# Taking out 45 products of the identity with itself in a vision-tower kernel on one core

## The chip, the cores and the metric

The kernel runs on one core of one Trainium2 chip. The metric is the device time of one execution in microseconds (us), taken as the median of several runs. The engines are TensorE (PE; its weight loads are shown as PEld), VectorE (DVE), ScalarE (ACT), GpSimd (POOL) and SyncE (SP), which issues the DMAs.

## The reference, cut to what matters

64 images give 49 tokens each, of 256 features. The tower embeds patches, adds an attention of 16 heads, and adds a mixture of eight experts with a choice of tokens by expert:

```python
h = tok(x, W, b)
h = h + attn(layernorm(h), w_qkv, w_proj, b_proj)
h = h + ffn(layernorm(h), Wr, Wqkv, Wo)

def ffn(X, Wr, Wqkv, Wo):            # per image: E = 8 experts, k = 6 tokens each
    logits = sigmoid(einsum('bth,eh->bte', X, Wr))
    topk_vals, topk_I = top_k(logits.transpose(0, 2, 1), k)
    Xg = take_along_axis(X, topk_I.reshape(B, E * k)[:, :, None], axis=1)
    Q, K, V = split(einsum('beki,eij->bekj', Xg, Wqkv), 3)
    Q, K = rope(Q, topk_I), rope(K, topk_I)
    scores = where(topk_I[..., :, None] >= topk_I[..., None, :], Q @ K.T / sqrt(128), -inf)
    AV = softmax(scores) @ V * topk_vals[..., None]
    return zeros.at[idx_flat].add(AV @ Wo)
```

## The kernel before, in words

The images are taken in 32 pairs of 98 tokens. Everything stays in SBUF from the patches to the output. The work is four blocks, one after the other, each with a program for every engine; an engine enters the next block when all have left the one before. The order of each engine's work is written out by hand, and the engines meet by semaphores.

- `build_attention` embeds, attends and projects all 32 pairs, in a loop over pairs with the engines at different pairs. It fills `h_all` (the residual) and `xn2_all` (the second layer norm), and `logits` (the router's). It ends at about 334 us.
- `build_routing` picks the tokens. ScalarE and VectorE make the gates (line 877 is the last step), TensorE transposes them (line 823), and VectorE finds the six largest of each image and expert in a chain of small steps that ends in `code_rows` (line 915). TensorE transposes the code (line 829), VectorE copies it (line 917) and compares it with the slot numbers in four parts (`chosen`, line 921). Then TensorE gathers tokens by products: for each of 8 quads of pairs, `gather(q)` multiplies `xn2_all` by `chosen` (line 841: 8 calls, 96 columns, 128-column weights) and a table of rotations by `chosen` (line 845: one call, 384 columns). An fp32 product is two instructions in the trace, so a quad is 16 instructions of line 841 and 2 of line 845. ScalarE and VectorE copy each quad out in two parts, high and low (lines 869, 930 and 933). Two sets of PSUM banks alternate. Meanwhile SyncE loads the first experts' weights, and ScalarE and GpSimd split them.
- `build_experts` runs the eight experts in a pipeline of ten steps. In step t TensorE does `queries_keys` of expert t (line 1049, three passes in fp32r), `transpose_attention` of t - 2 (line 1036, after the softmax on VectorE that ends with line 1190), `scores` of t - 1 (line 1071), `attend` of t - 2 (line 1080), `values` of t (line 1061) and `project` of t - 2 (line 1089). The rotation is done on VectorE (lines 1160, 1150) and GpSimd (line 1203). Steps 8 and 9 have no new expert: step 9 has only the transposes, the attention and the projection of the last one.
- `build_scatter` puts the experts' rows back to tokens. For each of 32 pairs TensorE does three transposes (lines 1267 and 1269), ScalarE copies them (line 1283), TensorE multiplies (line 1259), and VectorE adds `h_all` (line 1303). Lines 1292 and 1294 on VectorE fetch the rows of the next quad of pairs. SyncE stores a quad at a time.

`keep_clock_up` (line 80) issues products of the 128 x 128 fp32 identity with itself into a PSUM bank whose content is not used. It is called at five places, all on TensorE:

- in routing, 20 products between the transposes of the gates and the wait for the code (line 826);
- in routing, 6 products after the transposes of the code, before the first gather (line 832);
- in routing, 8 products after the last gather (line 851);
- in experts, 8 products at the end of step 8 (line 1107), ahead of the last expert's `transpose_attention`;
- in scatter, 3 products ahead of the first transposes (line 1274).

No other engine waits for any of them.

Of the kernel before, what the change touches and what calls it, by code (L numbers as in the profile page):

```python
# [12 lines left out]
P = 128  # L13
# [19 lines left out]
E, HP, SLOTS = 8, 128, 6  # L33
# [11 lines left out]
C_ID = 0  # L45
# [27 lines left out]
def three_passes(w, x):  # L73

    return ((w[0], x[0]), (w[1], x[0]), (w[0], x[1]))


def keep_clock_up(nc, consts, bank, count):  # L80

    ident = consts[:, C_ID:C_ID + P]
    for _ in range(count):
        nc.tensor.matmul(bank[:, 0:P], ident, ident, start=True, stop=True)  # L84


def exists(u, n):
# [683 lines left out]
def build_routing(nc, io, logits, xn2_all, consts, expert_weights, chosen_gate, slot_parts, slot_angles):  # L771
# [5 lines left out]
    with ExitStack() as ctx:  # L777
# [40 lines left out]
        @block.tensor  # L818
        def _(pe):
            ident = consts[:, C_ID:C_ID + P]  # L820
            pe.wait_ge(r_gate, 1)
            for h in range(HALVES):
                last = nc.tensor.transpose(p_rows[:, h * TOK:(h + 1) * TOK],
                                           gates[0:TOK, h * HALF * E:(h + 1) * HALF * E], ident[0:TOK, 0:TOK])
            last.then_inc(r_rowsT, 1)
            keep_clock_up(nc, consts, banks[0][0], 20)
            pe.wait_ge(r_code, 1)
            for h in range(HALVES):
                last = nc.tensor.transpose(p_cols[0:TOK, h * P:(h + 1) * P],
                                           code_rows[:, h * TOK:(h + 1) * TOK], ident)  # L830
            last.then_inc(r_codeT, 1)
            keep_clock_up(nc, consts, banks[0][0], 6)

            def gather(q):

                pe.wait_ge(r_chosen, q // (NQ // PARTS) + 1)
                wait(pe, g_dve, (q - 1) * (DC + 1))
                for n in range(QUAD):
                    for c in range(DC):
                        row = (q * QUAD + n) * D + c * P  # L840
                        nc.tensor.matmul(banks[q % 2][c][:, n * E * PS:(n + 1) * E * PS],
                                         xn2_all[0:TOK, row:row + P],
                                         chosen[0:TOK, q * QC + n * E * PS:q * QC + (n + 1) * E * PS],
                                         start=True, stop=True)
                nc.tensor.matmul(banks[q % 2][DC][:, 0:QC], consts[0:TOK, C_ROT:C_ROT + P],
                                 chosen[0:TOK, q * QC:(q + 1) * QC], start=True, stop=True).then_inc(g_mm, 1)

            for q in range(NQ):
                gather(q)

            keep_clock_up(nc, consts, p_rows, 8)

        def by_expert(dst, base, q, dtype=None):

# [129 lines left out]
def build_experts(nc, io, consts, weights, slot_parts, slot_angles, slot_out):  # L984

    with ExitStack() as ctx:
# [41 lines left out]
        @block.tensor  # L1028
        def _(pe):
            ident = consts[:, C_ID:C_ID + P]  # L1030

            def transpose_attention(u):
                wait(pe, d_norm, u + 1)
                wait(pe, a_aT, u)
                for g in range(NG):
                    last = nc.tensor.transpose(p_aT[0:GS, g * GS:(g + 1) * GS],
                                               a_e[:, g * GS:(g + 1) * GS], ident[0:GS, 0:GS])
                last.then_inc(m_aT, 1)

            def queries_keys(u, j):  # L1040
                wait(pe, weights.high_made, u + 1)
                wait(pe, weights.low_made, u + 1)
                wait(pe, a_rest, u)
                wait(pe, d_turn, 2 * u)
                wait(pe, d_rope, 2 * u)
                for k in range(2):
                    for n, (w, x) in enumerate(three_passes((weights.high[j], weights.low[j]), slot_parts)):
                        for c in range(DC):
                            last = nc.tensor.matmul(p_qk[:, k * 512:k * 512 + NS],
                                                    w[:, c * 3 * HP + k * HP:c * 3 * HP + (k + 1) * HP],  # L1050
                                                    x[:, (c * E + u) * NS:(c * E + u + 1) * NS],
                                                    start=n == 0 and c == 0, stop=n == 2 and c == DC - 1)
                last.then_inc(m_qk, 1)

            def values(u, j):
                wait(pe, a_v, u)
                for g in range(NG):
                    for n, (w, x) in enumerate(three_passes((weights.high[j], weights.low[j]), slot_parts)):
                        for c in range(DC):
                            x0 = (c * E + u) * NS + g * GS  # L1060
                            last = nc.tensor.matmul(p_v[0:GS, g * HP:(g + 1) * HP], x[:, x0:x0 + GS],
                                                    w[:, c * 3 * HP + 2 * HP:(c + 1) * 3 * HP],
                                                    start=n == 0 and c == 0, stop=n == 2 and c == DC - 1)
                last.then_inc(m_v, 1)

            def scores(u, j):
                wait(pe, g_s, u + 1)
                wait(pe, a_rest, u + 1)
                wait(pe, d_mask, u)
                for g in range(NG):  # L1070
                    last = nc.tensor.matmul(p_s[0:GS, g * GS:(g + 1) * GS], qk[j][:, g * GS:(g + 1) * GS],
                                            qk[j][:, NS + g * GS:NS + (g + 1) * GS], start=True, stop=True)
                last.then_inc(m_s, 1)

            def attend(u):
                wait(pe, a_aT, u + 1)
                wait(pe, a_v, u + 1)
                wait(pe, a_av, u)
                for g in range(NG):
                    last = nc.tensor.matmul(p_av[:, g * GS:(g + 1) * GS], v[u % 4][:, g * HP:(g + 1) * HP],  # L1080
                                            aT[:, g * GS:(g + 1) * GS], start=True, stop=True)
                last.then_inc(m_av, 1)

            def project(u):
                wait(pe, a_av, u + 1)
                wait(pe, weights.out_in[u % 4], 16 * (u // 4 + 1))
                wait(pe, a_o, DC * u)
                for c in range(DC):
                    last = nc.tensor.matmul(p_o[:, c * 512:c * 512 + NS], wo_e[u % 4][:, c * P:(c + 1) * P],
                                            avT[:], start=True, stop=True)  # L1090
                last.then_inc(m_o, 1)

            def step(t, j):
                if exists(t, E):
                    queries_keys(t, j)
                if exists(t - 2, E):
                    transpose_attention(t - 2)
                if exists(t - 1, E):
                    scores(t - 1, 1 - j)
                if exists(t - 2, E):  # L1100
                    attend(t - 2)
                if exists(t, E):
                    values(t, j)
                if exists(t - 2, E):
                    project(t - 2)
                if t == E:
                    keep_clock_up(nc, consts, p_qk, 8)

            run(pe, step)

        def leave(copy, u, c):
# [95 lines left out]
def build_scatter(nc, io, consts, h_all, slot_out, chosen_gate):  # L1207

    with ExitStack() as ctx:
# [42 lines left out]
        @block.tensor  # L1252
        def _(pe):
            ident = consts[:, C_ID:C_ID + P]

            def scatter(u, k):
                wait(pe, c_back, u + 1)
                wait(pe, c_fin, u - 1)
                nc.tensor.matmul(p_f[k % 2][0:TOK, 0:D], back[k % 2][:, DC * P:], back[k % 2][:, 0:D],  # L1259
                                 start=True, stop=True).then_inc(c_mm, 1)  # L1260

            def body(q, j, k, u):
                if k == 0:
                    wait(pe, c_in, (q + 1) * 2)
                wait(pe, c_back, u - 1)
                for c in range(DC):
                    nc.tensor.transpose(p_t[k % 2][0:ES, c * P:(c + 1) * P],  # L1267
                                        outs[j][:, (k * DC + c) * ES:(k * DC + c + 1) * ES], ident)
                nc.tensor.transpose(p_t[k % 2][0:ES, DC * P:DC * P + TOK], gts[j][0:TOK, k * ES:(k + 1) * ES],  # L1269
                                    ident[0:TOK, 0:TOK]).then_inc(c_T, 1)  # L1270
                if not (isinstance(u, int) and u == 0):
                    scatter(u - 1, k - 1)

            keep_clock_up(nc, consts, p_f[0], 3)
            quads(pe, body)
            scatter(PAIRS - 1, QUAD - 1)

# [113 lines left out]
```

## Time and profile before

| what | value |
|---|---|
| median of 3 runs | 473.64 us (472.51 to 479.23) |
| the profiled execution's own time | 473.99 us |
| its span, first to last instruction | 472.2 us |
| mean granted TensorE clock | 0.969 of full |
| TensorE busy | 421.4 us (89%), 4750 instructions |
| TensorE weight loads | 360.2 us (76%) |
| VectorE busy | 314.5 us (67%) |
| ScalarE busy | 206.4 us (44%) |
| GpSimd busy | 296.2 us (63%) |

The span leaves out 1.8 us that lie around the instructions. Durations come from this one execution. A busy TensorE is not TensorE at its peak: its instructions are pipelined and overlap, so the distance from start to start tells more than the duration of one. In a timeline row the first number is the start from the span's beginning, the second the time that the merged instructions took; in brackets stands how long the engine was idle before, and what released it. The granted clock is a share of full speed: 1.00 is 2.4 GHz, 0.50 is 1.2 GHz.

### The profile page before, as it was taken

The page shows a single profiled execution, that of the slowest core. Times are in us where ns is not written, and L with a number is a line of the kernel's source. Part 1 is how long each engine was busy: PE and PEld are TensorE (multiplying, and loading weights), DVE is VectorE, ACT ScalarE, POOL GpSimd, SP SyncE. Part 2 cuts the span into 40 slices and gives each one's busy share as a digit, 9 for nine tenths or more (in the row PEclk, how much of TensorE's full clock was granted, in tenths as well). Part 3 has the DMA queues.
Part 4 walks back from the last instruction along what each step waited for, and adds up shares of the span by engine and source line. Part 5 has one row for each costly group of instructions (what it writes and reads, how often), then busy time and mean ns, then how long its engine had stood idle before and what let it go on. Part 6 is the DMA issues. An engine that isn't in the chain of part 4 may idle for free. (4 is left out here: it accounts for less than half of the span.)

```text
span 472.2 us, 12498 instructions
## 1 busy us (share of the span) xinstructions
PE 421.4 (89%) x4750; PEld 360.2 (76%) x4750; DVE 314.5 (67%) x700; ACT 206.4 (44%) x537; POOL 296.2 (63%) x259
## 2 busy tenths in 40 slices
PE   4896789999999899999999988998699889997896
PEld 3786677888788788788788867676598879885674
DVE  3775376677477667676577577696576588893474
ACT  4335226436435635444534634643123355643453
POOL 7785179799979979979979948744150444521000
PEclk9998799999999999999999999999599999999799
DMA  7431000101101100111000000000200312200134
GB/s 237 162 104 28 26 27 28 53 20 29 35 27 28 52 29 28 36 44 28 27 28 1 3 2 1 3 3 0 90 0 1 93 46 76 58 1 0 35 112 126
DMA packets 13302, 20.40 MB, mean 43 GB/s; under 512 B 1152, under 2 KB 8768, under 8 KB 13248
## 3 DMA queue, kind: packets, MB, share of 16 engines
q1 hardware_dynamic: 13248, 19.64, 14.1%
q8 instruction: 38, 0.62, 0.6%
q14 instruction: 16, 0.13, 0.1%
HBM read 16.43 MB, written 3.21 MB: 42 GB/s over the span
## 5 line engine op out<-in xcount | busy, mean ns | idle before, releaser
L695 POOL TENSOR_SCALAR k_blocks<-k_turned,consts 128x784 f32<-128x784 f32 x28 | 63.2, 2261 | 0.0
L515 ACT COPY probsT<-p_pT 128x392 f32<-128x392 f32 x64 | 28.0, 488 | 50.4 <-PE p_pT L277 50.4
L726 POOL TENSOR_SCALAR xn<-h_all,moments,rstd 98x256 f32<-98x256 f32 x32 | 39.7, 1239 | 3.4
L764 POOL TENSOR_SCALAR xn_all<-h_all,moments,rstd 98x256 f32<-98x256 f32 x32 | 39.2, 1226 | 3.4
L761 POOL TENSOR_TENSOR rstd<-var_eps,minus_half 98x1 f32<-98x1 f32 x32 | 18.1, 566 | 36.5 <-DVE var_eps L662 36.4
L586 DVE TENSOR_TENSOR turn_cos<-p_s,consts 128x784 f32<-128x784 f32 x16 | 15.6, 974 | 34.7 <-PE p_s L302 34.7
L633 DVE TENSOR_REDUCE row_max<-p_s 128x16 f32<-128x784 f32 x32 | 31.1, 973 | 11.2 <-PE p_s L259 10.5
L689 POOL TENSOR_TENSOR patch_lo<-patches,patch_hi 128x588 fp32r<-128x588 f32 x22 | 32.0, 1456 | 8.8 <-ACT patch_hi L454 8.8
L337 PE MATMUL p_s<-w_tok_hi,patch_hi 128*98 128x256 f32 x192 | 31.2, 299 | 6.8 <-ACT w_tok_hi L479 6.8
L470 ACT COPY v_blocks<-p_s 49x128 f32<-49x128 f32 x128 | 33.2, 259 | 8.6 <-PE p_s L315 5.9
L522 ACT ACTIVATE probs<-scores 128x392 f32<-128x392 f32 x64 | 30.9, 531 | 11.1 <-DVE scores L638 11.1
L277 PE MATMUL p_pT<-consts,probs 128*128 128x128 f32 x256 | 34.9, 279 | 0.0
L277 PEld LDWEIGHTS p_pT<-consts,probs 128*128 128x128 f32 x256 | 27.4, 141 | 9.2 <-issue 9.2
L638 DVE TENSOR_TENSOR scores<-p_s,row_max 128x392 f32<-128x392 f32 x64 | 33.2, 560 | 1.1
L286 PE MATMUL p_mix<-w_proj,attnT 128*98 128x256 f32 x128 | 33.0, 380 | 0.7 <-ACT xn2T L543 0.6
L577 DVE TENSOR_TENSOR xnT_lo<-p_pT,xnT_hi 128x196 fp32r<-128x196 f32 x32 | 11.2, 350 | 32.6 <-ACT xnT_hi L461 32.6
L1203 POOL TENSOR_TENSOR qk<-straight,turned 64x768 f32<-64x768 f32 x8 | 14.6, 1824 | 26.0 <-issue 18.1
L668 DVE TENSOR_REDUCE row_sum<-probs 128x16 f32<-128x784 f32 x32 | 30.7, 959 | 0.0
L337 PEld LDWEIGHTS p_s<-w_tok_hi,patch_hi 128*98 128x98 f32 x192 | 24.7, 172 | 7.3 <-issue 5.9
L259 PE MATMUL p_s<-k_blocks,q_turned 32*49 32x196 f32 x1024 | 29.0, 334 | 0.0
L337 PE MATMUL p_s<-w_tok_hi,patch_lo 128*98 128x256 f32 x192 | 28.7, 286 | 0.2 <-DVE patch_lo L553 0.2
L337 PE MATMUL p_s<-w_tok_lo,patch_hi 128*98 128x256 f32 x192 | 28.5, 285 | 0.0
(159 smaller groups left out, 1141.7 us busy)
## 6 DMA issues: line engine op xcount, KB each, us to landing
patches<-in_patchesT SPq DMA_DIRECT2D x27, 294.0 KB, 2.8
out_rows<-final SPq DMA_DIRECT2D x8, 392.0 KB
w_e<-in_L_ffn_Wqkv SPq DMA_DIRECT2D x8, 384.0 KB, 3.5
k_blocks<-in_patchesT SPq DMA_DIRECT2D x5, 294.0 KB, 7.4
wo_e<-in_L_ffn_Wo SPq DMA_DIRECT2D x8, 128.0 KB, 2.6
k_blocks<-in_L_tok_W SPq DMA_DIRECT2D x2, 384.0 KB, 4.5
k_blocks<-in_L_attn_w_qkv SPq DMA_DIRECT2D x1, 768.0 KB, 8.9
consts<-in_consts SPq DMA_DIRECT2D x1, 344.0 KB, 7.7
```

The source lines that it names most:

```text
L277: last = nc.tensor.transpose(dst[:, g * P:(g + 1) * P], probs[t % 2][:, hp * P:(hp + 1) * P], ident)
L286: nc.tensor.matmul(p_mix[0:TOK, 0:D], attnT[:, c * TOK:(c + 1) * TOK], w_proj[:, c * D:(c + 1) * D], start=c == 0, stop=False)
L337: last = nc.tensor.matmul(p_s[0:TOK, embed_bank(u):embed_bank(u) + D], x[:, c * TOK:(c + 1) * TOK], w[:, c * D:(c + 1) * D], start=n == 0 ...
L470: nc.scalar.copy(view(v_blocks, TP * half, T, (p % (2 * GP) * IMGS + b) * D + half * HD, [[2 * HD, HPAIRS], [1, HD]]), view(p_s, TP * b, T ...
L522: nc.scalar.activation(view(probs[t % 2], 0, P, half * HPAIRS * TP, [[TP, HPAIRS], [1, T]]), view(scores, 0, P, half * HPAIRS * T, [[T, HP ...
L633: nc.vector.tensor_reduce(row_max[:], view(p_s, 0, P, 0, [[512, STRIPS], [T, SH], [1, T]]), AX, ALU.max).then_inc(dve_max, 1)
L638: nc.vector.tensor_tensor(view(scores, 0, P, half * 2 * SC, [[SC, 2], [T, SH], [1, T]]), view(p_s, 0, P, half * 1024, [[512, 2], [T, SH], ...
L668: nc.vector.tensor_reduce(row_sum[:], view(probs[t % 2], 0, P, 0, [[TP, HEADS], [1, T]]), AX, ALU.add).then_inc(dve_sum, 1)
L689: nc.gpsimd.tensor_tensor(patch_parts[u % 2][1][:], raw_patches(u), patch_parts[u % 2][0][:].bitcast(F32), ALU.subtract).then_inc(pool_plo, 1)
L695: nc.gpsimd.tensor_scalar(view(k_blocks[g % 2], 0, P, j * T, [[GI * SC, 2], [SC, GI], [1, T]]), view(k_turned, 0, P, 0, [[GT, 2], [T, GI], ...
L726: nc.gpsimd.tensor_scalar(xn[u % 2][0:TOK, :], h_all[0:TOK, u * D:(u + 1) * D], moments[0:TOK, 0:1], rstd[0:TOK, 0:1], ALU.subtract, ALU.m ...
L764: nc.gpsimd.tensor_scalar(xn2_all[0:TOK, u * D:(u + 1) * D], h_all[0:TOK, u * D:(u + 1) * D], moments2[0:TOK, 0:1], rstd2[0:TOK, 0:1], ALU ...
```

## The change

The five calls of `keep_clock_up` and the function are removed. Nothing else changes: no wait, no order, no buffer.

```diff
--- before.py
+++ after.py
@@ -75,13 +75,6 @@
 
 
     return ((w[0], x[0]), (w[1], x[0]), (w[0], x[1]))
-
-
-def keep_clock_up(nc, consts, bank, count):
-
-    ident = consts[:, C_ID:C_ID + P]
-    for _ in range(count):
-        nc.tensor.matmul(bank[:, 0:P], ident, ident, start=True, stop=True)
 
 
 def exists(u, n):
@@ -823,13 +816,11 @@
                 last = nc.tensor.transpose(p_rows[:, h * TOK:(h + 1) * TOK],
                                            gates[0:TOK, h * HALF * E:(h + 1) * HALF * E], ident[0:TOK, 0:TOK])
             last.then_inc(r_rowsT, 1)
-            keep_clock_up(nc, consts, banks[0][0], 20)
             pe.wait_ge(r_code, 1)
             for h in range(HALVES):
                 last = nc.tensor.transpose(p_cols[0:TOK, h * P:(h + 1) * P],
                                            code_rows[:, h * TOK:(h + 1) * TOK], ident)
             last.then_inc(r_codeT, 1)
-            keep_clock_up(nc, consts, banks[0][0], 6)
 
             def gather(q):
 
@@ -848,7 +839,6 @@
             for q in range(NQ):
                 gather(q)
 
-            keep_clock_up(nc, consts, p_rows, 8)
 
         def by_expert(dst, base, q, dtype=None):
 
@@ -1103,8 +1093,6 @@
                     values(t, j)
                 if exists(t - 2, E):
                     project(t - 2)
-                if t == E:
-                    keep_clock_up(nc, consts, p_qk, 8)
 
             run(pe, step)
 
@@ -1271,7 +1259,6 @@
                 if not (isinstance(u, int) and u == 0):
                     scatter(u - 1, k - 1)
 
-            keep_clock_up(nc, consts, p_f[0], 3)
             quads(pe, body)
             scatter(PAIRS - 1, QUAD - 1)
```

## Rows read from the trace of the kernel before

**Rows 1.** The page, part 2: granted TensorE clock in 40 slices, in tenths
```profile
PEclk9998799999999999999999999999599999999799
```

**Rows 2.** Busy us by stretch: PE, PEld, DVE, ACT, POOL; clock, DMA share
```profile
330.00:337.00 7.00, 2.31 (x11) 1.83 (x12) 2.05 (x2) 1.32 (x6) 1.89 (x3) 0.50 0.22 65
...
345.10:364.40 19.30, 19.28 (x144) 17.30 (x145) 13.62 (x24) 6.02 (x14) 7.24 (x2) 1.00 0.00 1
...
432.70:439.30 6.60, 4.27 (x18) 2.29 (x18) 0.00 (x0) 1.81 (x4) 0.00 (x0) 0.74 0.00 0
...
439.30:442.70 3.40, 3.39 (x14) 2.90 (x15) 0.83 (x2) 0.90 (x2) 0.00 (x0) 0.50 0.02 5
...
442.70:468.30 25.60, 24.97 (x154) 17.87 (x152) 17.95 (x46) 13.53 (x30) 0.00 (x0) 1.00 0.38 110
...
50.10:57.00 6.90, 4.95 (x17) 4.79 (x18) 2.41 (x4) 1.80 (x4) 1.47 (x1) 0.51 0.15 43
```

**Rows 3.** Line 84 by form: ns min/median/max, first and last start
```profile
L84 PE MATMUL p_g<-consts x52: 274/275/473, 337.3 to 344.7; 128*128 128x128 f32 x52
...
L84 PE MATMUL p_f<-consts x6: 421/421/551, 439.3 to 440.5; 128*128 128x128 f32 x6
```

**Rows 4.** Timeline of routing: start us, us, engine, line
```profile
342.36 0.36 DVE L915 TENSOR_TENSOR code_rows<-order,taken 128x196 f32<-128x196 f32 x1
...
343.22 0.38 PE L829 MATMUL p_cols<-consts,code_rows 128*98 128x128 f32 x2
```

**Rows 5.** Line 84 alone in a cold and a full stretch: PE, PEld, clock
```profile
337.30:340.27 2.97, 2.95 (x14) 2.97 (x15) 0.50 0.53 170
340.27:343.20 2.93, 2.93 (x28) 2.92 (x26) 1.00 0.00 0
```

**Rows 6.** Timeline of the gather: the last products of two quads
```profile
349.41 0.84 PE L845 MATMUL p_g<-chosen,consts 98*128 98x384 f32 x2
...
351.84 0.84 PE L845 MATMUL p_g<-chosen,consts 98*128 98x384 f32 x2
```

**Rows 7.** Timeline from the end of the gather to the second expert
```profile
364.00 0.84 PE L845 MATMUL p_g<-chosen,consts 98*128 98x384 f32 x2
...
365.58 1.02 DVE L933 TENSOR_TENSOR slot_rows_lo<-p_g,slot_rows_hi 128x384 f32 x2
...
367.07 0.59 PE L1049 MATMUL p_qke<-slot_rows_hi,w_e_hi 128*128 128x384 f32 x2 [0.45 <-PEq L777]
...
372.52 0.58 PE L1049 MATMUL p_qke<-slot_rows_hi,w_e_hi 128*128 128x384 f32 x2 [1.08 <-DVE straight L1150]
```

**Rows 8.** Timeline of the last two experts, TensorE and VectorE
```profile
425.05 1.65 DVE L1190 TENSOR_TENSOR a_e<-a_e,inv 96x384 f32<-96x384 f32 x1
...
426.75 0.54 PE L1036 MATMUL p_aTe<-consts,a_e 96*96 96x96 f32 x4 [1.60 <-DVE a_e L1190]
...
429.55 1.56 PE L1089 MATMUL p_oe<-avT,wo_e 128*128 128x384 f32 x4 [0.57 <-ACT avT L1132]
...
431.11 0.55 DVE L1190 TENSOR_TENSOR a_e<-a_e,inv 96x384 f32<-96x384 f32 x1
...
432.73 0.50 PE L1036 MATMUL p_aTe<-consts,a_e 96*96 96x96 f32 x4
...
433.79 1.13 PE L1080 MATMUL p_ave<-aT,v 96*128 96x96 f32 x8 [0.56 <-ACT aT L1124]
...
435.49 2.61 PE L1089 MATMUL p_oe<-avT,wo_e 128*128 128x384 f32 x4 [0.57 <-ACT avT L1132]
```

**Rows 9.** Timeline of the first scatter steps, and two steps near its end
```profile
439.78 0.35 DVE L1294 COPY gts<-chosen_gate 98x384 f32<-98x384 f32 x1
...
440.72 0.64 PE L1267 MATMUL p_t<-consts,outs 128*96 128x128 f32 x2
...
464.87 0.64 PE L1259 MATMUL p_f<-back 96*98 96x256 f32 x2
...
465.66 0.59 PE L1259 MATMUL p_f<-back 96*98 96x256 f32 x2
```

## The prediction

> **What bounds the kernel now.** I read the page first: TensorE is busy for 89% of the span, VectorE 67%, and the clock line shows the full level almost everywhere, with a dip to 5 in the slice from 330 us and a smaller one at 437 us [rows 1]. The removed products can act in two ways: as work that stands in front of real work, and as activity that keeps or restores TensorE's clock (1.2 GHz shows as 0.50, 2.4 GHz as 1.00). So the second view is the busy time by stage with the granted clock [rows 2], the third the removed instructions [rows 3], then the timeline around each of the five places [rows 4, 6 to 9].
>
> Line 84 gives 45 products, and each is two instructions: 40 and 12 into p_g, 16 into p_rows, 16 into p_qke and 6 into p_f, 90 in all; the first and the last of these groups are shown [rows 3]. The gather (345.1 to 364.4) runs at 1.00 with TensorE busy 19.28 of 19.30 us: TensorE bounds it. So it does scatter from 442.7 on (24.97 of 25.60 us) [rows 2].
>
> What the level did: it was down through 330 to 337 and until 340.27, 2.95 us after the first removed product at 337.3 [rows 2, 3, 5]. It fell again inside 432.7 to 439.3 (mean 0.74, so at full for 48% of 6.6 us, to about 435.9) and was back at 442.7, 3.4 us after the products of scatter began at 439.3. Once earlier it was down for 6.9 us from 50.1 [rows 2, 3]. So where work comes again, a cold stretch lasts 3.4 to 6.9 us.
>
> **What the clock costs.** In two nearly equal stretches line 84 has 14 instructions at 0.50 (2.97 us, 0.211 us each) and 28 at 1.00 (2.93 us; two of them only overlap the edges, so 0.112 each) [rows 5]. Of each cold microsecond 0.47 us is lost where TensorE sets the pace. For a quad of the gather: the period is 351.84 - 349.41 = 2.43 us now [rows 6], made of 16 instructions of line 841, whose 128-column weight load is that of line 84, and 2 of line 845 with 384 columns. Cold that is 16 x 0.211 = 3.4 us and 2 x 0.65 us (four of 384 columns took 2.61 us at 435.49, mostly cold [rows 8]), 4.7 us together.
>
> **The change part by part**, against the profiled execution (span 472.2 us, 473.99 us with what lies around it; the median of the runs, 473.64, is 0.35 us less).
>
> A. The 20 and the 6 products of routing as a burden. Line 915 ends the code at 342.72, but the transposes of line 829 start at 343.22 [rows 4], behind the last of the 40 instructions. Elsewhere TensorE starts 0.05 us after its release (line 1036 at 426.75, line 1190 ending at 426.70 [rows 8]). Without the products they start at 342.77 and take some 0.6 us cold for 0.38, so they end at 343.37 instead of 343.60, 0.23 us earlier, and lines 917, 921 and 841 with them. The 6 end at 344.97 at the latest, before the gather's stretch at 345.1 [rows 2, 3]: they cost nothing. A = -0.2. Bounds 0 (the start is no earlier) and -0.5 (the whole wait).
>
> B. The gather then starts at about 344.9 at the low level, as only two transposes precede it. I take a cold stretch of 5.0 us, the middle of 3.4 and 6.9: 5.0 x 0.47 = +2.35. Bounds +1.6 and +3.2; that it never rises is rival 2. VectorE and ScalarE are busy 13.62 and 6.02 of 19.3 us [rows 2] and absorb nothing of it.
>
> C. The 8 products after the gather save nothing: line 933 on VectorE ends at 366.60, and the next stage starts after that [rows 7]. They are cover, though. Without them TensorE idles from the end of the gather, 364.84, to 367.07, 2.2 us. The level stood through 1.60 us of idle ahead of 426.75, and it fell at 435.9 after pieces with gaps of 0.56 us [rows 8]. I give a fall 6 in 10. Then some 3.4 us of the first expert run cold. The first line 1049 is followed by VectorE, whose line 1150 releases the second at 372.52, and TensorE has only 1.08 us of idle ahead of that [rows 7]; the queries and keys, not the values, are on that path, so nearly all of 3.4 x 0.47 = 1.6 us is late. C = +1.0; bounds 0 and +3.2 (6.9 us cold).
>
> D. The 8 products in experts stand on the path: line 1190 ends at 431.66, line 1036 starts at 432.73, behind them [rows 8]. So line 1036, the attention, the projection and scatter's start come 1.0 us earlier. Against it, the level may fall before the last attention instead of 0.4 us into the last projection: line 1080's 1.13 us becomes up to 2.1. I take half of the difference, +0.4. The projection is cold already (2.61 us against 1.56 at 429.55). D = -0.6. Bounds -2.05 (the level outlives the projection, another 1.05 us back) and +0.3.
>
> E. The 3 products in scatter take 1.62 us cold from 439.31 and delay line 1267: its data are there at 440.13 (end of line 1294), it starts at 440.72 [rows 9]. That gives 0.55 us back. But scatter's own work stays cold longer: 442.67 - 440.72 = 1.95 us now, about 3.5 without the head start. A pair takes 465.66 - 464.87 = 0.79 us at full level and cold about 2 x 0.211 (line 1267), 0.16 (line 1269, 98 columns for 128) and 4 x 0.211 (line 1259, twice 256 columns), 1.43 us [rows 5, 9]. So 0.45 of each cold microsecond is lost, and 1.5 us more of them cost 0.65. E = +0.1; bounds -1.2 and +1.4.
>
> Sum: -0.2 + 2.35 + 1.0 - 0.6 + 0.1 = +2.65 us, so 473.99 + 2.65 = 476.6 us, 0.6% over the median.
>
> Do transposes keep the clock up? In 439.3 to 442.7, before the rise, the 14 instructions are the 6 removed ones and 8 of scatter's, whose pattern is three transposes to two products, and from 442.7 to 468.3 the level stays at 1.00 with that pattern [rows 2, 9]. The Trainium skill ("TensorE: Matmul & The Clock Gate", Part 4: PE-mode transpose) says that transpose mode doesn't bring on the full clock, since it isn't counted as busy in the same way. By it scatter would stay cold without its head start, which is rival 4; by the rows it rises, and the sum stands.
>
> **The rivals.**
> 1. Not slower: the end of experts and scatter give back more than the gather loses. The last expert's chain starts 1.0 us earlier and outruns the fall of the clock, so that its projection takes 1.56 instead of 2.61 us, and line 1267 starts 0.55 us earlier: -2.6. It decides where the gather's cold stretch is under 2.8 / 0.47 = 6 us and the level stands through the idle of part C. With 3.4 us cold: -0.2 + 1.6 - 2.6 = -1.2, 472.8 us. For it: the 1.0 us in front of line 1036 is plain. Against: TensorE has pieces and gaps there in any case [rows 8].
> 2. The gather never regains the full level, since each 96-column instruction waits for a 128-column weight load, while the rises in the trace came after line 84 or as wide work. Price: 8 x (4.7 - 2.43) = +18.2 in place of B's 2.35: 492.5 us. Against: TensorE would be busy there without a gap [rows 2].
> 3. The longer stretches: B +3.2 and C +3.2, the rest as above: 479.7 us. The 6.9 us from 50.1 speak for it, the 2.95 and 3.4 us of the two restarts against [rows 2, 5].
> 4. Transposes don't bring the level back, and scatter stays cold: about 28 more pairs at 1.43 - 0.79 = 0.64 us, +17.9 in place of E's 0.65: 494 us. Against: the rise at 442.7 [rows 2].
>
> **How the numbers follow.** Forecast 0.58, rival 1 0.20, rival 2 0.12, rival 3 0.07, rival 4 0.03. The forecast's own range is 474.5 (B 1.6, C 0, D -1.0) to 479.0 us (B 3.2, C 1.6, D +0.3). Downwards the range takes in rival 1; upwards rival 3, with some room because the level may fall at other moments from one execution to the next (the three runs of before span 472.51 to 479.23). Rivals 2 and 4 stay out: 472.8 to 481.5. Two per cent, 9.5 us, is about what a measurement here can tell from no change. Slower by more needs rival 2 or 4, with a little for ill luck: 0.16. All good bounds together give less than 4 us, so faster by more is 0.01, and within 2% 0.83.
>
> **What would show it.** Right: granted clock 0.50 over the first 3 to 7 us of the gather, with line 841 at about twice its spacing, and 1.00 after; line 829 about 0.05 us after line 915 ends; line 1036 so after line 1190, and line 1267 after line 1294; often a dip between 367 and 374. Wrong: a gather at 1.00 from its start (B falls away, 1 to 2 us faster), a gather or a scatter cold to its end, or a last expert whose chain starts no earlier.

## The result, and the profile after

The changed kernel takes 495.52 us, the median of 6 runs (491.46 to 499.35), against 473.76 us before. The ratio is 1.0429, 95% interval 1.0349 to 1.0509: 4.3% slower, where 0.6% was forecast. The time lies outside the predicted range and beside rival 2's 492.5 us. The profiled execution took 494.86 us, with a span of 493.1 us and a mean granted clock of 0.914 (0.969 before).

The clock line of the page answers to [rows 1]:

```profile
PEclk9997799999999999999999999985555789999798
```

The dip from 330 us is now four slices of 5, with slices of 7 and 8 behind it, where before one slice read 5. The stretches of the same trace say where (us; busy us and instructions of PE, PEld, DVE, ACT and POOL; clock, DMA share, GB/s), to be read against [rows 2]:

```profile
344.90:382.80 37.90, 37.88 (x144) 32.49 (x144) 13.57 (x24) 6.02 (x14) 7.22 (x2) 0.50 0.00 0
...
385.00:388.10 3.10, 3.09 (x10) 3.10 (x11) 0.00 (x0) 0.67 (x1) 1.82 (x1) 0.50 0.53 169
388.20:401.70 13.50, 10.13 (x86) 9.56 (x85) 9.52 (x13) 4.74 (x7) 5.59 (x4) 1.00 0.24 69
401.80:405.10 3.30, 3.30 (x22) 3.30 (x19) 3.10 (x5) 1.27 (x2) 1.57 (x1) 0.50 0.00 0
405.20:459.70 54.50, 48.50 (x374) 42.04 (x373) 40.52 (x58) 27.57 (x54) 18.19 (x10) 1.00 0.11 32
459.90:466.60 6.70, 6.56 (x22) 4.86 (x23) 2.43 (x6) 2.22 (x6) 0.00 (x0) 0.50 0.00 0
466.70:490.40 23.70, 21.82 (x133) 15.37 (x131) 15.59 (x40) 11.72 (x26) 0.00 (x0) 1.00 0.42 122
```

The gather, 144 instructions as before, takes 37.9 us instead of 19.3, at 0.50 from end to end and busy throughout. The level then came back 3.1 us into the first expert. The timeline of the same trace (start us, us) shows the rest. Line numbers are those of the changed kernel: its lines 821, 832, 836, 1039 and 1247 are lines 829, 841, 845, 1049 and 1259 of the kernel before.

```profile
342.69 0.66 PE L821 MATMUL p_cols<-consts,code_rows 128*98 128x128 f32 x2 [5.24 <-DVE code_rows L905]
344.87 3.73 PE L832 MATMUL p_g<-chosen,xn_all 98*128 98x96 f32 x16 [1.51 <-DVE chosen L911]
...
376.55 1.54 PE L836 MATMUL p_g<-chosen,consts 98*128 98x384 f32 x2
...
381.24 1.54 PE L836 MATMUL p_g<-chosen,consts 98*128 98x384 f32 x2
...
385.01 0.98 PE L1039 MATMUL p_qke<-slot_rows_hi,w_e_hi 128*128 128x384 f32 x2 [2.23 <-PEq L770]
...
391.86 0.58 PE L1039 MATMUL p_qke<-slot_rows_hi,w_e_hi 128*128 128x384 f32 x2 [1.08 <-DVE straight L1138]
```

A quad lasts 381.24 - 376.55 = 4.69 us, against 2.43 before [rows 6] and 4.7 reckoned. The end of experts answers to [rows 8], the start of scatter to [rows 9]:

```profile
447.58 0.53 PE L1026 MATMUL p_aTe<-consts,a_e 96*96 96x96 f32 x4 [1.60 <-DVE a_e L1178]
...
452.55 0.54 PE L1026 MATMUL p_aTe<-consts,a_e 96*96 96x96 f32 x4 [0.61 <-DVE a_e L1178]
...
455.35 1.56 PE L1079 MATMUL p_oe<-avT,wo_e 128*128 128x384 f32 x4 [0.57 <-ACT avT L1120]
...
458.99 0.42 PE L1255 MATMUL p_t<-consts,outs 128*96 128x128 f32 x2 [2.09 <-DVE gts L1281]
```

The last transposes of experts now follow line 1178 (before: 1190) without delay, and the last projection takes 1.56 us where it took 2.61. Scatter's first transposes start 0.06 us after their data (the end of line 1281, 458.93), and at the full level. The level falls 0.8 us later, and 6.7 us of scatter are cold.

How late each event is, after minus before, shows where the 20.9 us of the span came from:

| event | before | after | late by | added since the event above |
|---|---|---|---|---|
| transposes of the gates | 336.94 | 336.86 | -0.1 | |
| first product of the gather | 345.12 | 344.87 | -0.25 | -0.2 |
| first product of experts | 367.07 | 385.01 | 17.9 | +18.2 |
| second expert's queries | 372.52 | 391.86 | 19.3 | +1.4 |
| last transposes but one of experts | 426.75 | 447.58 | 20.8 | +1.5 |
| last transposes of experts | 432.73 | 452.55 | 19.8 | -1.0 |
| last projection | 435.49 | 455.35 | 19.9 | 0.0 |
| first transposes of scatter | 440.72 | 458.99 | 18.3 | -1.6 |
| end of the span | 472.2 | 493.1 | 20.9 | +2.6 |

### The profile page after: what moved, and what is told of

Its sections match the earlier page's. It is cut to its first block and busy times, and to the rows that moved or that the text cites. A ratio compares the mean times of both kernels' runs of the same rounds, so it can differ in the third digit from the quotient of the medians.

```text
span 493.1 us, 12318 instructions
## 1 busy us (share of the span) xinstructions
PE 433.2 (88%) x4660; PEld 368.3 (75%) x4660; DVE 314.7 (64%) x700; ACT 206.1 (42%) x537; POOL 295.3 (60%) x259
## 5 line engine op out<-in xcount | busy, mean ns | idle before, releaser
L961 POOL TENSOR_TENSOR w_e_lo<-w_e,w_e_hi 128x768 fp32r<-128x768 f32 x8 | 14.5, 1814 | 37.6 <-ACT w_e_hi L956 37.6
L832 PEld LDWEIGHTS p_g<-chosen,xn_all 98*128 98x128 f32 x128 | 29.1, 333 | 6.2 <-issue 4.2
L1191 POOL TENSOR_TENSOR qk<-straight,turned 64x768 f32<-64x768 f32 x8 | 14.6, 1824 | 27.5 <-issue 18.2
L832 PE MATMUL p_g<-chosen,xn_all 98*128 98x96 f32 x128 | 28.7, 419 | 1.5 <-DVE chosen L911 1.5
```

## The experiments

"Before" in a ratio is the kernel before, run on the same chip beside the kernel of the row. The diffs are cut to the lines that matter. Each trace is of one execution.

**Which of the five places it is.** Four kernels keep some of the products.

```diff
 # e1_only20: lines 832, 851, 1106-1107, 1274 out
 # e2_routing_in: lines 1106-1107, 1274 out
 # e3_routing_out: lines 826, 832, 851 out
 # e4_only6: lines 826, 851, 1106-1107, 1274 out
```

> Only the 20 products ahead of the code are kept, 25 are out. Theory (the gather can't raise the clock by itself, but holds it once it is up): granted clock 1.00 through the gather, time near before, 472 to 476 us. Rival (it is the other 25 products, or the sum of them, that matter): the gather cold to its end, 490 us or more; or it falls again inside the gather, 478 to 488 us.

> The 34 products of routing are kept, the 8 of experts and the 3 of scatter are out. Theory (all of the loss lies in routing; at the other two places they stand in front of real work and cost about what they give): within 2 us of before, 471.5 to 475.5 us, line 1036 about 1 us earlier against line 1190. Rival (a share of the loss lies at the tail): 477 us or more.

> The 34 products of routing are out, the 11 of experts and scatter are kept. Theory: the whole of the loss is here, granted clock 0.50 from the gather's start to its end, 491 to 498 us as with all 45 out. Rival (the losses add up over the places): 480 to 488 us.

> Only the 6 products between the code's transposes and the gather are kept: about 2.6 us of wide work right ahead of the gather. Theory (the gather's own products don't raise the clock, and 2.6 us are less than the 2.95 and 3.4 us after which it rose in the trace of before): gather cold in most or all executions, 488 to 498 us. Rival (a short run of wide products together with the gather is enough): risen within 4 us of the gather's start, 474 to 478 us.

| kernel | kept | median us | ratio to before (95%) |
|---|---|---|---|
| e1_only20 | 20 | 498.15 | 1.0527 (1.0481 to 1.0572) |
| e2_routing_in | 20, 6, 8 | 474.18 | 1.0017 (0.9977 to 1.0057) |
| e3_routing_out | experts 8, scatter 3 | 498.71 | 1.0474 (1.0408 to 1.0540) |
| e4_only6 | 6 | 476.88 | 1.0053 (1.0036 to 1.0069) |

All of the loss lies in routing: with its 34 products in nothing is lost, with them out all of it is. The theory failed twice, though. The 20 alone don't save the gather, and the 6 alone do, against my expectation for both. e2_routing_in came as expected, e3_routing_out 0.7 us above its range with the cold gather that was expected. The stretches of e1_only20 show what happened:

```profile
339.40:342.70 3.30, 3.30 (x30) 3.10 (x29) 2.33 (x9) 0.05 (x1) 0.00 (x0) 1.00 0.05 16
342.70:344.20 1.50, 0.05 (x1) 0.00 (x0) 1.37 (x3) 0.00 (x0) 0.00 (x0) 1.00 0.00 0
344.30:346.10 1.80, 1.80 (x16) 1.80 (x17) 1.80 (x3) 0.00 (x0) 0.00 (x0) 1.00 0.00 0
346.30:387.10 40.80, 38.57 (x144) 33.17 (x143) 13.37 (x26) 7.93 (x18) 9.06 (x3) 0.50 0.05 16
```

The 20 raised the level, then TensorE idled 1.5 us until the slots came. The gather started at 1.00, the level fell 2 us into it, and it didn't come back. All four executions took 495.01 us or more. In e4_only6 the 6 products bridge that same idle and run into the gather:

```profile
332.40:346.00 13.60, 5.02 (x23) 4.62 (x24) 9.75 (x27) 1.62 (x4) 0.14 (x1) 0.50 0.25 78
346.00:352.00 6.00, 6.00 (x49) 5.47 (x47) 3.79 (x8) 1.72 (x4) 4.78 (x1) 1.00 0.00 0
```

The level came back at 346.0, 3.1 us after the first of the 6 (342.86) and 0.6 us into the gather, which then held it. So the gather of 98 rows, entered without a gap, keeps the level, but in no trace did it raise the level by itself.

**Why the gather doesn't raise it.** The 20 products of line 826 stand in for the gather, with other shapes. "Rows" are the rows of the array that a product uses, "columns" the moving columns that it streams. All have 128-column weights, and while cold their instructions start about 0.21 us apart, whichever the shape. The other 25 are out.

```diff
-        nc.tensor.matmul(bank[:, 0:P], ident, ident, start=True, stop=True)
+        nc.tensor.matmul(bank[:, 0:96], ident, ident[0:128, 0:96], start=True, stop=True)           # m1
+        nc.tensor.matmul(bank[:, 0:128], ident[0:98, :], ident[0:98, 0:128], start=True, stop=True)  # m2
+        nc.tensor.matmul(bank[:, 0:96], ident[0:98, :], ident[0:98, 0:96], start=True, stop=True)    # m3
+        nc.tensor.matmul(bank[:, 0:128], ident[0:64, :], ident[0:64, 0:128], start=True, stop=True)  # m4
```

> The 20 products ahead of the code stay, with 128 rows of the array but 96 moving columns; the other 25 are out. They take 8.4 us if they stay cold, as the 128-column weight loads set the pace. Theory A (the level looks at how much of the time columns stream, so 96 columns against 128-column loads is what keeps the gather cold): stays at 0.50. Theory B (the 98 of 128 rows are what holds the gather back, columns alone are not): rises to 1.00 about 3 to 4 us after the first one, as with 128 x 128.

> The 20 products with 98 rows and 128 moving columns, the other 25 out. Theory A: rises to 1.00 within 4 to 7 us. Theory B: stays at 0.50 for all 8.4 us.

> The 20 products in the gather's own shape, 98 rows and 96 columns, the other 25 out. Both theories: stays at 0.50 for all 8.4 us, then the gather is cold too. Rival (the gather is cold for another reason than its shape, such as the waits before it): rises as 128 x 128 did.

> The 20 products with only 64 rows and 128 columns, the other 25 out. Theory A (rows don't matter): rises to 1.00 within 4 to 7 us. Theory B: stays at 0.50 for all 8.4 us.

One stretch of each while line 84 runs cold, in this order (m1, m2, m3, m4):

```profile
338.80:345.20 6.40, 6.40 (x32) 6.40 (x31) 4.84 (x21) 0.83 (x1) 0.00 (x0) 0.50 0.24 76
```

```profile
339.00:344.50 5.50, 5.50 (x28) 5.50 (x27) 4.84 (x21) 0.83 (x1) 0.00 (x0) 0.50 0.28 91
```

```profile
337.30:345.90 8.60, 8.60 (x42) 8.60 (x42) 4.84 (x21) 0.83 (x1) 0.00 (x0) 0.50 0.17 56
```

```profile
337.00:345.80 8.80, 8.80 (x41) 8.58 (x41) 4.84 (x21) 0.80 (x1) 0.00 (x0) 0.50 0.14 50
```

| shape, rows x columns | level |
|---|---|
| 128 x 128 (before, e1) | up 2.95 and 2.9 us after the first product |
| 128 x 96 (m1) | up at 345.25, 6.5 us after |
| 98 x 128 (m2) | up at 344.6, 5.6 us after |
| 98 x 96 (m3), as the gather | not up in 8.6 us |
| 64 x 128 (m4) | not up in 8.8 us |

Neither theory A (columns alone) nor B (rows alone) holds. TensorE is busy without a gap in all of them, and its instructions start as far apart; what differs is the rows and the columns. With 96 columns or with 98 rows alone the level still rose, with both together, or with 64 rows, it did not. Each is one execution, so the times of the rises are rough, and the kernels' times are no verdict: 480.06 us for m2, and 501.87, 499.77 and 495.13 us for m1, m3 and m4, whose gathers were cold, m1's from 0.4 us after its start.

m2 also bears on e1_only20. It has the same idle in front of the gather, 1.51 us, but there the level held:

```profile
346.50:348.05 1.55, 0.04 (x2) 0.00 (x1) 1.44 (x3) 0.00 (x0) 0.00 (x0) 1.00 0.00 0
348.05:367.00 18.95, 18.95 (x143) 17.10 (x144) 13.50 (x24) 6.02 (x14) 7.24 (x2) 1.00 0.00 1
```

So this idle does not always cost the level. What decides it is open.

**The same on the gather itself.** All 45 products are out, and the gather, line 845's products of before included, uses all 128 rows, the last 30 of them zeros.

```diff
+            nc.gpsimd.memset(xn2_all[96:P, :], 0.0).then_inc(s_xz, 1)
...
-                                         xn2_all[0:TOK, row:row + P],
-                                         chosen[0:TOK, q * QC + n * E * PS:q * QC + (n + 1) * E * PS],
+                                         xn2_all[:, row:row + P],
+                                         chosen[:, q * QC + n * E * PS:q * QC + (n + 1) * E * PS],
...
-                nc.tensor.matmul(banks[q % 2][DC][:, 0:QC], consts[0:TOK, C_ROT:C_ROT + P],
-                                 chosen[0:TOK, q * QC:(q + 1) * QC], start=True, stop=True).then_inc(g_mm, 1)
+                nc.tensor.matmul(banks[q % 2][DC][:, 0:QC], consts[:, C_ROT:C_ROT + P],
+                                 chosen[:, q * QC:(q + 1) * QC], start=True, stop=True).then_inc(g_mm, 1)
...
+            nc.gpsimd.memset(chosen[96:P, :], 0.0).then_inc(r_zero, 1)
```

> All 45 products are out, and the gather's own products take 128 rows of the array instead of 98: the rows behind the 98 tokens are zeros in both operands, so the result is the same. Its instructions, their columns and its time at either level are the same. Theory (how much of the array the gather fills is what keeps it cold: 98 rows times 96 of 128 columns; with 128 rows it fills as much as the 128 x 96 products, after which the level rose): the level rises inside the gather, 4 to 8 us after its start, 476 to 483 us. Rival (rows don't matter here, the pattern of the gather does): cold to its end, 492 us or more.

```profile
351.90 3.73 PE L845 MATMUL p_g<-chosen,xn_all 128*128 128x96 f32 x16 [1.51 <-DVE chosen L924]
355.42 1.54 PE L849 MATMUL p_g<-chosen,consts 128*128 128x384 f32 x2
356.75 2.51 PE L845 MATMUL p_g<-chosen,xn_all 128*128 128x96 f32 x16
359.10 0.84 PE L849 MATMUL p_g<-chosen,consts 128*128 128x384 f32 x2
359.77 1.92 PE L845 MATMUL p_g<-chosen,xn_all 128*128 128x96 f32 x16
```

```profile
351.90:357.90 6.00, 6.00 (x24) 5.39 (x25) 3.31 (x5) 0.81 (x2) 3.37 (x1) 0.50 0.00 0
358.00:375.00 17.00, 16.52 (x121) 14.32 (x120) 10.51 (x21) 5.51 (x13) 3.77 (x2) 1.00 0.00 1
```

Nothing but the rows changed in these instructions, and the level rises 6 us into the gather: 16 of them take 3.73 us, then 1.92. This is what the prediction's part B had assumed for 98 rows. The kernel takes 486.11 us, 1.0233 (1.0185 to 1.0281), above the 476 to 483 expected: the zeroing of `xn2_all` on GpSimd takes 6.96 us near the start, and the gather starts 7.0 us late (351.90 for 344.87 in the changed kernel). Less that it would be 479 us, an estimate. The four executions took 483.57 to 487.59 us; with 7.0 us of delay and a cold gather they would have taken some 502 us, so the gather rose in all of them.

**The 8 after the gather.** Taken out with experts' and scatter's (e5_20_6: lines 851, 1106-1107, 1274), and alone (d2_no_8_after: line 851).

> The 20 and the 6 of routing are kept, the 8 after the gather, the 8 of experts and the 3 of scatter are out. Theory (the 6 bridge the 1.5 us between the code's transposes and the gather, which is where the level fell with the 20 alone; the 8 after the gather cover 2.2 us of idle): gather at 1.00, a dip at the start of experts in some executions, 474 to 479 us. Rival 1 (the 8 after the gather do nothing): as with 34 kept, 472 to 475.5 us. Rival 2 (the idle at the gather's end costs as much as the one at its start): 480 us or more.

> Only the 8 products after the gather are out, 37 kept. Theory (with 26 kept and 19 out the time was 5.1 us above 34 kept, and the profile had two dips, one at the first expert and a longer one at the third; both come from these 8): 478 to 481 us, a dip at the experts' start in the profile. Rival (the dips depend on where in an execution they fall, and the 8 give 1 to 2 us on the mean): 475 to 477 us.

e5_20_6 took 479.27 us, 1.0123 (1.0071 to 1.0175), and d2_no_8_after 479.28 us, 1.0090 (1.0055 to 1.0125). That is 0.3 us above the theory's range for the first and inside it for the second. Both have two dips in experts that the kernel before hasn't, here in d2_no_8_after (each has a third later on):

```profile
368.10:371.40 3.30, 3.30 (x14) 3.26 (x14) 0.47 (x1) 0.47 (x1) 1.76 (x1) 0.50 0.66 176
385.10:391.90 6.80, 6.80 (x34) 6.06 (x34) 5.25 (x8) 1.98 (x4) 2.21 (x2) 0.50 0.01 2
```

The first is the one that part C forecast, in front of it 2.2 us of idle. The second lies at the third expert, where TensorE waits 1.9 us for line 1190 in the trace of before too, without a fall there. The 8 are worth 0.9% or 4.3 us, four times my term; the two dips, 10.1 us long, would cost 4.7 us at 0.47 of a cold microsecond.

**The 8 of experts, and a better place for some of the 20.** c1_no_experts8 takes out lines 1106-1107 alone. c2_early also issues 6 of the 20 ahead of the wait for the gates:

```diff
+            keep_clock_up(nc, consts, banks[0][0], 6)
             pe.wait_ge(r_gate, 1)
...
-            keep_clock_up(nc, consts, banks[0][0], 20)
+            keep_clock_up(nc, consts, banks[0][0], 14)
```

> Only the 8 products of experts are out, 37 kept. Theory (they stand 1.0 us in front of the last expert's transposes, and the level falls a little later all the same): 0.5 to 1 us faster than before, 472.8 to 474.2 us. Rival (they also keep the level up for the last projection): same or 0.5 to 1.5 us slower.

> The 8 of experts are out, and of the 20 products 6 are issued ahead of the wait for the gates, where TensorE is idle for 3 us, and 14 after. Theory (the level rises up to 2.5 us earlier, so the products after the gates are done before the code comes and delay it less): 0.3 to 1.5 us faster than with the 8 of experts out alone, 471.5 to 473.5 us. Rival (the gates' transposes and the short work between them break the run, so nothing rises earlier): the same as with the 8 out alone.

c1_no_experts8 is faster than both kernels: 472.06 us, 0.9949 (0.9927 to 0.9971), 0.7 us below its theory's range. In its profile the level stays up from 341.3 to the end of scatter:

```profile
432.69 0.54 PE L1036 MATMUL p_aTe<-consts,a_e 96*96 96x96 f32 x4 [0.61 <-DVE a_e L1188]
433.79 1.13 PE L1080 MATMUL p_ave<-aT,v 96*128 96x96 f32 x8 [0.56 <-ACT aT L1122]
435.49 1.56 PE L1089 MATMUL p_oe<-avT,wo_e 128*128 128x384 f32 x4 [0.57 <-ACT avT L1130]
438.25 0.91 PE L84 MATMUL p_f<-consts 128*128 128x128 f32 x6 [1.20 <-PEq L986]
```

```profile
341.30:467.50 126.20, 114.80 (x848) 97.91 (x847) 90.26 (x158) 55.62 (x111) 34.53 (x17) 1.00 0.17 49
```

c2_early gives 0.9948 (0.9918 to 0.9978), no more, as its rival had it, and one of its twelve executions took 493.6 us, as long as a cold gather makes it; no profile of that one exists. Against e2_routing_in (1.0017) c1_no_experts8 differs by the 3 products of scatter alone: they are worth 0.7% or 3.2 us by these ratios, and 2.1 us by the medians (474.18 and 472.06), which were taken on two chips.

**Are 6 enough?** d1_6_8_3 is c1_no_experts8 without the 20 of line 826. d3_10_8_3 is the same with 10 products at line 832 in place of 6.

> Out are the 20 ahead of the code and the 8 of experts; kept are the 6 before the gather, the 8 after it and the 3 of scatter. Theory (the 6 alone start the gather's rise, the 20 are only needed so that the gather starts at full, worth about 3 us of cold gather, and they cost nothing where they end in time): 473 to 475.5 us, 1 to 3 us slower than with the 20 in (472.06). Rival 1 (the 20 often hold the code's transposes back by as much as they give): 471 to 472.8 us. Rival 2 (6 are not enough in some executions): single executions above 488 us.

> As with 6, 8 and 3 kept, but 10 products in place of the 6 before the gather. Theory (the level rises before or at the gather's start more often, but the gather starts up to 1.5 us later, since 10 take 4.3 us cold where 2.6 are free until the slots come): 0 to 1.5 us slower than with 6, 473.5 to 476 us, and no execution above 480. Rival (the 6 failed in some executions, 10 don't): faster than with 6 on the median.

d1_6_8_3 took 480.90 us, 1.0129 (1.0092 to 1.0166), outside all that I expected, and 4 us more than e4_only6, which has 11 products fewer. d3_10_8_3 took 478.97 us, 1.0075 (1.0044 to 1.0106), 3.0 us above the expected range, and its executions lay between 473.63 and 482.38 us. Its median is lower than that with 6, but the two intervals overlap. No execution of either reached 488 us, so the gather rose in all. In d1_6_8_3's trace the level is down for 17 us from the last experts into scatter:

```profile
331.90:348.80 16.90, 7.29 (x35) 6.50 (x34) 10.88 (x28) 1.80 (x5) 1.37 (x2) 0.50 0.20 63
386.50:393.20 6.70, 6.70 (x33) 5.80 (x33) 5.07 (x8) 1.82 (x4) 2.02 (x2) 0.50 0.00 0
434.30:451.20 16.90, 13.88 (x43) 9.24 (x43) 3.64 (x9) 4.37 (x10) 0.00 (x0) 0.50 0.00 0
```

From the first expert to the start of scatter its code is that of e4_only6, and the level had risen 1.8 us into the gather (0.6 us there), so the difference lies mostly behind the gather. Why the level falls at 434 in the one and at 445 in the other stays open.

## Why the prediction was wrong, step by step

- What bounds the kernel, and the price of a cold microsecond: right. A cold quad was 4.69 us against 4.7. One reading was off: the level was down not once but twice before 330 us, also from 43.3 to 46.7, and of the 6.9 us from 50.1 TensorE idled the first 1.9. So cold stretches under work were at most 4.9 us long. With this B would have been smaller still, and no nearer to what came.
- A, the 20 and 6 as a burden: right in size. The transposes of the code start 0.06 us after their release, the gather 0.17 us earlier against the gates, for -0.2. That the 6 cost nothing was right too; that they were worth nothing was implied and wrong, since e1_only20 without them has a cold gather.
- B is the step that failed: "I take a cold stretch of 5.0 us, the middle of 3.4 and 6.9". It took the length of a cold stretch from places where mostly 128-row products of 128 columns or more ran, and gave it to a gather of 98 rows and 96 columns, on the ground that TensorE would be busy without a gap. It was busy 37.88 of 37.90 us and the level didn't move. m3 shows the same for products of this shape (one execution), and g128 shows that the gather does raise the level when only its rows are changed. Rival 2 named this outcome and its price (18.2 us; measured 18.2), but gave as its cause the weight loads and columns alone, and a chance of 0.12. The level rose in m1 with those columns and loads, and in g128, so that cause alone doesn't do it: the rows count as well. The Trainium skill ("TensorE: Matmul & The Clock Gate", Why this matters for your kernels) advises to keep TensorE busy continuously to get to the full clock. In this gather that was not enough.
- C, a fall at the start of experts: the mechanism was right, the term mis-sized. In the changed kernel the first expert was cold for its first 3.1 us anyway, since the gather had left the level down, for +1.4; a second dip at the third expert, which I hadn't foreseen, came to +1.5. Alone the 8 are worth 4.3 us, where I had +1.0 and a bound of 3.2.
- D, the 8 of experts: the 1.0 us ahead of the transposes was right. The +0.4 against it didn't come in the changed kernel: the projection came back from 2.61 to 1.56 us as in the bound of -2.05, and taking the 8 out alone gives -0.5% or 2.4 us. This much of rival 1 was true. It is not so in every execution: in the traces of d1_6_8_3, g128 and m1, without the 8 too, the last attention is cold (2.02 us for 1.13), as that term supposed, and so is the projection.
- E, the 3 of scatter: 0.55 us back, as forecast, but 6.7 us cold. From its first transposes to the end scatter gave +2.6 us where the prediction had 0.65, so E came to +2.05, against +0.1 in the sum and a bound of +1.4. By e2_routing_in against c1_no_experts8 the 3 are worth 2.1 to 3.2 us.
- Rival 4, transposes that don't bring the level back: scatter didn't stay cold. With no product of the identity ahead of it, it raised the level itself, at 466.6, with three transposes to two instructions of line 1247 (one fp32 product). Whether the transposes did a part of it or line 1247 alone is not shown. The rule of the Trainium skill (same page, Part 4: PE-mode transpose), by which scatter would have stayed cold, doesn't decide here.

With the measured terms the sum for the profiled execution is -0.2 + 18.2 + 2.9 (C) - 1.0 (last transposes) - 1.6 (projection and start of scatter) + 2.6 = 20.9 us.

## What to carry to other kernels

That an engine is busy without a gap doesn't say that its clock will rise: look at which shapes ran before each rise in the trace, and if the work at hand has fewer rows and columns than those, price it cold from end to end before giving that outcome a small chance. Filler products earn their place where they run without a gap into such work (here 6 of them decide 19 us, with the 20 in or out), and they cost where a chain of small dependent steps waits behind them (the 8 of experts, 2.4 us). Test each place alone, as the filler of one place sets the state in which the next is entered.

## What the runs showed that I had not expected

- Rows of the array matter beside columns: 98 x 128 and 128 x 96 products raised the level, 98 x 96 and 64 x 128 in 8.6 and 8.8 us did not.
- 1.5 us of idle followed by the gather went with the loss of a level that had been up for 3.3 us (e1_only20), and e1_only20 took 19 us more than e5_20_6, which has the 6 besides. With the same idle m2's gather kept the level, in its one execution.
- A dip at the third expert stands in 12 of the 17 traces, and in none of the four that keep the 20, the 6 and the 8 of routing together; the one other without it is m4's. What sets it is not settled.
